# Group next to last ranked in the attention, and the last additions on VectorE, a group behind its scaled additions

**Trace summary.** One profiled execution on the slowest core, in us unless ns is written; L12 is line 12 of the kernel. 1 busy time (PEld: TensorE's weight loads), 2 busy tenths in 40 slices (PEclk: granted clock), 3 DMA queues, 4 the chain that ended last, 5 costly groups with the idle time before them and its releaser, 6 DMA issues. The chain is left out here.

```text
span 1925.7 us, 39053 instructions
## 1 busy us (share of the span) xinstructions
PE 1615.8 (84%) x12652; PEld 1198.1 (62%) x12668; DVE 1276.1 (66%) x3412; ACT 1207.2 (63%) x4191; POOL 766.4 (40%) x736
## 2 busy tenths in 40 slices
PE   4399999689999769999789966899649999849993
PEld 3355555379999636666588955445526666628992
DVE  5599999478888766677557746312346887745554
ACT  2189999089999547878657743333238878813443
POOL 2145555235555541212057836001331445443443
PEclk9799999689999879999989978899769999959996
DMA  3320000110000033333092020100035453342224
GB/s 128 73 109 1 1 1 1 34 45 2 1 1 2 28 99 84 94 89 89 24 299 93 1 88 21 74 0 1 0 109 148 117 160 108 91 159 63 63 60 145
DMA packets 65607, 130.29 MB, mean 68 GB/s; under 512 B 10638, under 2 KB 27073, under 8 KB 63289
## 3 DMA queue, kind: packets, MB, share of 16 engines
q1 hardware_dynamic: 55418, 106.96, 19.0%
q10 hardware_dynamic: 5616, 12.06, 1.9%
q0 software_dynamic: 4384, 8.89, 1.3%
HBM read 92.77 MB, written 52.53 MB: 75 GB/s over the span
## 5 line engine op out<-in xcount | busy, mean ns | idle before, releaser
L599 POOL TENSOR_TENSOR B_E<-B_E,B_r 128x512 f32<-128x512 f32 x256 | 268.0, 1047 | 263.9 <-DVE B_r L581 263.9
L1513 ACT ACTIVATE L_E<-L_sc,L_negm 128x128 f32<-128x128 f32 x1024 | 300.4, 405 | 111.8 <-DVE L_negm L1386 110.7
L593 ACT ACTIVATE B_E<-B_logits,B_m 128x32 f32<-128x32 f32 (+1 forms) x1792 | 364.3, 374 | 9.1 <-DVE B_m L562 8.1
L1386 DVE TENSOR_REDUCE L_negm<-L_sc 128x4 f32<-128x512 f32 x256 | 174.5, 684 | 80.4 <-PE L_sc L1618 71.4
L562 DVE TENSOR_REDUCE B_m<-B_logits 128x16 f32<-128x512 f32 (+1 forms) x256 | 172.6, 675 | 38.0 <-PE B_logits L553 30.7
L1616 PE MATMUL L_sc<-KS,L_QS 128*128 128x512 f32 x256 | 140.7, 550 | 57.4 <-DMA L_QS<-L_qsplit 37.8
L576 DVE TENSOR_REDUCE B_r<-B_E 128x16 f32<-128x512 f32 (+1 forms) x256 | 172.7, 675 | 2.5 <-POOL B_E L599 1.3
L1521 ACT ACTIVATE L_PT<-L_pt 128x512 f32<-128x512 f32 x256 | 167.0, 654 | 0.6 <-PE L_pt L1626 0.6
L551 PE MATMUL B_logits<-B_phihi,B_xhi 128*128 128x512 f32 x256 | 154.0, 601 | 5.1 <-DVE B_philo L538 2.5
L1626 PE MATMUL L_pt<-ident,L_E 128*128 128x128 f32 x1024 | 156.0, 275 | 1.6 <-ACT L_PT L1521 1.6
L1626 PEld LDWEIGHTS L_pt<-ident,L_E 128*128 128x128 f32 x1024 | 122.9, 141 | 23.8 <-ACT L_E L1513 2.1
(11 more groups left out here) (354 smaller groups left out, 3698.6 us busy)
## 6 DMA issues: line engine op xcount, KB each, us to landing
route_rows<-in_F_fill SPq DMA_DIRECT2D x33, 516.0 KB, 19.5
KS<-L_ksplit SPq DMA_DIRECT2D x192, 64.0 KB
L_QS<-L_qsplit SPq DMA_DIRECT2D x42, 256.0 KB
F_xg<-route_rows SPq DMA_DIRECT2D x71, 64.5 KB, 1.9
ew<-in_expert_w SPq DMA_DIRECT2D x1, 4096.0 KB, 15.5
L_cT<-in_ctxT SPq DMA_DIRECT2D x16, 256.0 KB, 4.4
L_ksplit<-L_khi SPq DMA_DIRECT2D x16, 256.0 KB, 2.0
L_ksplit<-L_klo SPq DMA_DIRECT2D x16, 256.0 KB, 2.3
```

The lines of the kernel that those rows point to most:

```text
L593: ins = nc.scalar.activation(e[:, cols], self.bank(k)[:, cols], ACT.Exp, bias=self.m[:, k % 4, g:g + 1])
L599: self.st.nc.gpsimd.tensor_tensor(e, e, self.r[:, k % 2, :].unsqueeze(2) .to_broadcast([128, self.ng, self.size]), ALU.mult).then_inc(self ...
L1386: nc.vector.tensor_reduce(negm[:, k % 4, :], sc[k % 2][:].rearrange("p (h k) -> p h k", h=NHG), AX.X, ALU.max, negate=True).then_inc(s["ma ...
L1513: ins = nc.scalar.activation(e[:, h * 128:(h + 1) * 128], sc[k % 2][:, h * 128:(h + 1) * 128], ACT.Exp, bias=negm[:, k % 4, h:h + 1])
```

**Timings so far.**

- median of three runs (lowest, highest): 1932.45 us (1932.33, 1938.41)
- the profiled execution, its own time: 1928.11 us
- its span in the trace: 1925.7 us
- TensorE busy in the span: 1615.8 us (84%)
- VectorE busy: 1276.1 us (66%)
- ScalarE busy: 1207.2 us (63%)
- GpSimd busy: 766.4 us (40%)
- start of the last stage in the span: 1700.12 us
- first and last scatter of routed rows in the last stage: 1712.08 us, 1731.70 us
- first and last scatter of results in the tile loop: 1745.38 us, 1893.42 us
- last addition on GpSimd: 1915.84 us

**Task.**

```python
def _L3_ffn_ref(x, gate_w, gate_b, w1, b1, w2, b2):
    flat = x.reshape(-1, D)
    logits = flat @ gate_w + gate_b
    topv, topi = lax.top_k(logits, TOP_K)                 # TOP_K = 2
    topw = softmax(topv)
    routing = zeros_like(logits).at[arange(T)[:, None], topi].set(topw)
    def body(acc, params):
        W1e, b1e, W2e, b2e, we = params
        h = gelu(flat @ W1e + b1e, approximate=False)
        return (acc + (h @ W2e + b2e) * we[:, None], None)
    final, _ = lax.scan(body, zeros_like(flat), (w1, b1, w2, b2, routing.T))
    return final
...
x = x + tanh(g_xattn[3]) * _L3_xattn_ref(_layernorm(x), ctx, ctx, mask, Wq, bq, Wk, bk, Wv, bv, Wo, bo)
x = x + tanh(g_ffn[3]) * _L3_ffn_ref(_layernorm(x), gate_w, gate_b, w1, b1, w2, b2)
```

**Modification.** In the last attention the row transpose of group 6 is now put in with group 7's work, and behind the last attention step come its logits on TensorE, the move of its rows on ScalarE, the completion of its rows on GpSimd, and, behind the statistics of group 7, all of its ranking steps on VectorE. The last stage ranks group 7 alone. It scatters group 6 as its first work on GpSimd, and then group 7. The bias products have one PSUM bank instead of two and stand in the tile loop's iterations 1 to 8 instead of ahead of it, on TensorE and on VectorE. At the end VectorE adds the two results of a group after the scaled additions of the next group, and GpSimd adds nothing.

```diff
@@ -1132,9 +1132,11 @@
             for use in ROUTE_PUT:
                 if n >= 2 and ROUTE_PUT[use] == w:
                     turn_of[use, n - 2] = len(turn_of)
-            if route and 0 < n < NG - 1 and w == NORMALISE:
+            if route and n and w == NORMALISE:
                 turn_of["rows", n - 1] = len(turn_of)
-    turn_of["out", NG - 1] = len(turn_of)
+    for use, m in (("logits", NG - 2), ("out", NG - 1), ("ranks", NG - 2)):
+        if route or use == "out":
+            turn_of[use, m] = len(turn_of)
 
     with Stage(nc, name) as st:
         xn = [st.sb(f"xn{u}", [128, GB, D]) for u in range(2)]
@@ -1325,6 +1327,8 @@
                     tail.gpsimd(g, n - 1, (n - 1) % 2)
                 if route and n >= 2:
                     route.scatter(g, n - 2, range(2, route.PUTS))
+            if route:
+                route.complete(g, NG - 2)
             tail.gpsimd(g, NG - 1, (NG - 1) % 2)
 
         @block.vector
@@ -1495,6 +1499,9 @@
             add_output(NG - 1)
             steps.need(add_constant(NG - 1))
             tail.vector(v, NG - 1, (NG - 1) % 2, steps, None)
+            for w in range(UG):
+                for half in range(2):
+                    route_part(NG - 2, w, half)
 
         @block.scalar
         def _(a):
@@ -1528,6 +1535,13 @@
                     a.wait_ge(s_qin[n % 2], 16 * 3 * (n // 2))
                 for i, part in enumerate((hi["q"], lo["q"])):
                     a.dma_start(split_d["q"][n % 2][i], part[:].bitcast(F32)).then_inc(s["q_put"], 16)
+
+            def move_rows(m):
+                t = turn_of["rows", m]
+                a.wait_ge(s["aux_full"], t + 1)
+                if m:
+                    a.wait_ge(s["aux_full"], turn_of["logits", m - 1] + 1)
+                nc.scalar.activation(xrT[:], aux[t % 2][:], ACT.Copy).then_inc(free(t), 1)
 
             put_q(0)
             a.wait_ge(s["q_put"], 32)
@@ -1544,13 +1558,11 @@
                     if n + 1 < NG and w == UPPER["q"] + 2:
                         put_q(n + 1)
                     if route and n >= 2 and w == 0:
-                        t = turn_of["rows", n - 2]
-                        a.wait_ge(s["aux_full"], t + 1)
-                        if n >= 3:
-                            a.wait_ge(s["aux_full"], turn_of["logits", n - 3] + 1)
-                        nc.scalar.activation(xrT[:], aux[t % 2][:], ACT.Copy).then_inc(free(t), 1)
+                        move_rows(n - 2)
             for k in range(NU - TURN, NU):
                 move(k)
+            if route:
+                move_rows(NG - 2)
 
         @block.tensor
         def _(t):
@@ -1675,7 +1687,11 @@
                 if k % 2:
                     attend(k - ATTEND - 1)
                     attend(k - ATTEND)
+            if route:
+                put_route("logits", NG - 2)
             output(NG - 1)
+            if route:
+                put_route("ranks", NG - 2)
 
 
 
@@ -2425,7 +2441,7 @@
     NT, NC = route.NT, TOPK * B
     ROWS = NC * S
     RG, RY = 6, 4
-    LAST = (NG - 2, NG - 1)
+    LAST = (NG - 1,)
 
     with Stage(nc, name) as st:
         xT = [st.sb(f"xnT{u}", [128, GD]) for u in range(2)]
@@ -2456,7 +2472,7 @@
         hb = [st.bank(f"h{u}") for u in range(2)]
         tb = [st.bank(f"t{u}") for u in range(2)]
         yb = [st.bank(f"y{u}") for u in range(2)]
-        initb = [st.bank("init"), xb]
+        initb = st.bank("init")
         s = {k: st.sem(k) for k in (
             "w_in", "w2_in", "c_in", "blk_in", "zeroed", "v_step", "rows_ps", "xT_done", "logits", "ranked", "diff", "exp",
             "G_ready", "GT_ps", "GT_ready", "etab_ready", "rtab_ready", "named", "xT_ps", "xs_ready", "h_ps", "h_ready",
@@ -2504,9 +2520,9 @@
         @block.gpsimd
         def _(g):
             nc.gpsimd.memset(blk[:], 0.0).then_inc(s["zeroed"], 1)
+            route.scatter(g, NG - 2)
             for m in LAST:
                 route.complete(g, m)
-            for m in LAST:
                 route.scatter(g, m)
 
             def bring(i):
@@ -2517,11 +2533,6 @@
 
             for i in range(NT):
                 bring(i)
-            for n in range(NG):
-                g.wait_ge(s["part_sum"], n + 1)
-                g.wait_ge(s["scaled"], n + 1)
-                cols = slice(n * GB, (n + 1) * GB)
-                nc.gpsimd.tensor_tensor(xgroup(p, n), yl[0][:, cols, :], yl[1][:, cols, :], ALU.add).then_inc(s["x_new"], 1)
 
         @block.vector
         def _(v):
@@ -2601,11 +2612,9 @@
             def initial(n):
                 v.wait_ge(s["init_ps"], n + 1)
                 xn = xgroup(p, n)
-                nc.vector.scalar_tensor_tensor(xn, initb[n % 2][:].rearrange("p (a d) -> p a d", a=GB), p.gate[:, gate:gate + 1], xn,
+                nc.vector.scalar_tensor_tensor(xn, initb[:].rearrange("p (a d) -> p a d", a=GB), p.gate[:, gate:gate + 1], xn,
                                                ALU.mult, ALU.add).then_inc(s["init_used"], 1)
 
-            for n in range(NG):
-                initial(n)
             split_x(0)
             split_x(1)
             for i in range(NT + 1):
@@ -2613,6 +2622,14 @@
                     split_x(i + 2)
                 if i:
                     move(i - 1)
+                if 1 <= i <= NG:
+                    initial(i - 1)
+            def total(n):
+                v.wait_ge(s["part_sum"], n + 1)
+                v.wait_ge(s["scaled"], n + 1)
+                cols = slice(n * GB, (n + 1) * GB)
+                nc.vector.tensor_tensor(xgroup(p, n), yl[0][:, cols, :], yl[1][:, cols, :], ALU.add).then_inc(s["x_new"], 1)
+
             v.wait_ge(s["init_used"], NG)
             for n in range(NG):
                 v.wait_ge(yl_in[n], 32)
@@ -2621,13 +2638,16 @@
                     ins = nc.vector.scalar_tensor_tensor(yl[0][:, b, :], yl[0][:, b, :], gsc[:, 0, b:b + 1],
                                                          p.X[:, b, :], ALU.mult, ALU.add)
                 ins.then_inc(s["part_sum"], 1)
+                if n:
+                    total(n - 1)
+            total(NG - 1)
 
         @block.scalar
         def _(a):
             a.dma_start(w2[:], d[name + "_w2"].rearrange("p e c o -> p e (c o)")).then_inc(s["w2_in"], 16)
-            for u in range(2):
-                a.wait_ge(s["rows_ps"], u + 1)
-                nc.scalar.activation(xT[u][:], hb[u][:], ACT.Copy).then_inc(s["xT_done"], 1)
+            for m in LAST:
+                a.wait_ge(s["rows_ps"], m - LAST[0] + 1)
+                nc.scalar.activation(xT[m % 2][:], hb[m % 2][:], ACT.Copy).then_inc(s["xT_done"], 1)
             a.wait_ge(s["diff"], 1)
             nc.scalar.activation(dif[:], dif[:], ACT.Exp).then_inc(s["exp"], 1)
             a.wait_ge(s["GT_ps"], 1)
@@ -2715,16 +2735,13 @@
                 ins.then_inc(s["y_ps"], 1)
 
             def initial(n):
-                if n >= 2:
-                    t.wait_ge(s["init_used"], n - 1)
-                nc.tensor.matmul(initb[n % 2][:], GT[:, n, :], blk[:], start=True, stop=True).then_inc(s["init_ps"], 1)
-
-            for n in range(NG):
-                initial(n)
+                if n:
+                    t.wait_ge(s["init_used"], n)
+                nc.tensor.matmul(initb[:], GT[:, n, :], blk[:], start=True, stop=True).then_inc(s["init_ps"], 1)
+
             t.wait_ge(s["etab_ready"], 1)
             t.wait_ge(s["w2_in"], 16)
             t.wait_ge(s["w_in"], 32)
-            t.wait_ge(s["init_used"], NG)
             turn_x(0)
             turn_x(1)
             PER = 8
```

**Estimate beforehand.** It took GpSimd's scatters to bound the last stage's start, TensorE the tile loop and GpSimd's additions the end. -10.1 + 4.2 + 6.3 - 1.4 = -1.0 us gave 1931.4 us, between 1926.0 and 1936.5.

**After the run.** New time over old: 0.9966, so close to no change.

The changed kernel takes 1921.09 us in the median of 22 runs (1915.63 to 1936.02), the kernel before 1930.64 us in 22 runs beside it. The medians lie 9.6 us apart; the ratio over all these runs, by which this document goes, is 0.9966 with a 95% interval of 0.9952 to 0.9979, so 6.5 us faster (4.1 to 9.3). Run once more on a chip beside other kernels it had a ratio of 0.9951 (0.9929 to 0.9973).

The account below looks back on a forecast made before the run.

Parts of the forecast that it names:

- (2): Attention's end: eighteen dependent VectorE steps after the last group's statistics make it end about 4.2 us later.
- (4): Kernel's end: additions on VectorE take 1.83 to 1.87 us a group instead of 1.26 + 0.75, saving 1.4 us over eight.
- (3): Tile loop: eight bias products at 0.85 us each on busy TensorE add 6.8, less perhaps 0.5, so 6.3 us.
- 1: Last stage's start to first expert tile: eight GpSimd scatters at 1.26 us each leave the path, saving about 10.1 us.
- 5: Tile loop's start: a slower clock rise, with no TensorE work right ahead, would add some 3 to 5 us, giving 1936 us.

**Why the prediction was wrong.**

Main cause of the measured outcome: the end of the kernel, not the ranking. An engine leaves a stage through a drain, an instruction that a timeline of work does not show; GpSimd's ended behind its last work in every stage. Its last drain took 8.48 us; it began only at GpSimd's last addition and held the last barrier 5.0 us beyond the arrival of SyncE, which waits for the stores. With the additions on VectorE, GpSimd is through with its work 24 us before the end, and the drain runs unseen. The additions' own pace gives 2.5 us more. The ranking's gain and the price of the bias products in the tile loop, 10.2 and 9.8 us, nearly cancel. Together the last stage goes from 225.6 to 217.7 us in the traces. The prediction had 1.0 us and no change that matters, 1931.4 us between 1926.0 and 1936.5; measured were 1921.09 us, and by the ratio to the kernel before 6.5 us less (4.1 to 9.3). Two of its steps failed in their mechanism, the end of the attention (2) and the end of the kernel (4), both because GpSimd's drain was not seen, and one in its size, the bias products (3).

1. *The scatters of routed rows set when the tile loop starts, and eight of them leave this path: 10.1 us.* Right: the first tile is read 10.2 us earlier in the last stage.

2. *The attention ends about 4.2 us later, for eighteen VectorE steps follow the last group's statistics.* Wrong: 0.0. From the attention's last reciprocal to the next stage's first work it is 12.40 us with and without the ranking, in all nine traces within 0.01. The steps are there, and VectorE ends 4.6 us later than before. But the stage was held by GpSimd. Its drain of 5.10 us ends 4.01 us behind its last instruction, the power of the last group's variance, and lies in what the trace shows as 4.95 us of idle time between that power and the next stage; VectorE's ranking ends 0.5 us before the drain. The prediction in effect took that idle time for the fixed price of a barrier behind whichever engine ends last.

3. *Eight bias products add 6.3 us to a loop in which TensorE is saturated.* The mechanism is right, the size was too small: 9.8 us. Half of the 1.7 us by which bias products followed one another at half the clock gave 0.85 us each; at full clock an iteration with one takes 3.38 us and one without 2.14, so about 1.23 each, and no iteration absorbed any. Among other products a bias product costs more than in a row of its like: the next product starts 1.05 us behind its start at full clock, and 2.00 at half. What makes up the rest of the 1.23 is open. With the bias products left out the loop took 158.4 us, as before the change, the last stage 208.4, and the kernel 1.0% less than before (ratio 0.9898, 0.9870 to 0.9926).

4. *At the end 1.4 us are saved.* Wrong by far: 7.3 us from the last scatter of results to the end. The pace was undervalued a little: the records of an addition and of the next scaled additions overlap, so a group takes 1.65 us instead of the 1.83 to 1.87 that the sum of the two gave. Above all the sum ended with the last addition. The 8.6 us from there to the end of the kernel were in effect taken as fixed, and 4.9 of them were GpSimd's drain. Two runs show this from both sides. With the changed kernel and one wait more, by which GpSimd leaves the stage behind VectorE's last addition, it is 8.8 us again. With the kernel before and a drain written ahead of GpSimd's additions, it is 3.6 us and the last stage is 4.6 us shorter, although the additions are where they were.

5. *If the clock rose later in the loop, with no TensorE work right ahead of it, 3 to 5 us more.* A late rise exists, and it is larger, but idle time ahead of the loop does not make it: with the bias products left out TensorE stood idle for 8.6 us ahead of the loop, and the clock rose 5.0 us behind the first transpose. In two of four traces with bias products in the loop's start it rose 18 and 28 us behind it, and the loop took 6 and 11 us more; there the first bias product began before the rise, in the two others behind it. It did not happen in the two profiled runs of the change as it stands, and with the bias products twenty iterations later, or left out, or ahead of the loop the rise came after 5 us each time.

The three errors, 4.2 us in the attention and 5.9 at the end against 3.5 in the loop, leave 6.6 us, which is the step from the predicted 1.0 to the 7.8 us of the traces within two tenths. That the forecast was not further off is luck: the error in the loop took back a third of the other two.

The Trainium skill says in "SBUF — State Buffer", section "Who interferes with whom", that a VectorE instruction with two inputs in SBUF contends with a GpSimd instruction that reads SBUF. The traces agree: in the kernel before, six of VectorE's 32 scaled additions, each beside one of GpSimd's additions of 1.30 to 1.33 us, lasted 1.34 to 1.36 us, and the other 26 0.34 to 0.35; in the changed kernel, with GpSimd idle, all 32 lasted 0.35 to 0.36 (shortest, median and longest in ns, before and after):

```profile
L2621 DVE SCALAR_TENSOR_TENSOR F_yl<-F_yl,F_gsc,X x32: 337/342/1355, 1899.7 to 1915.4; 128x128 f32<-128x128 f32 x32
...
L2638 DVE SCALAR_TENSOR_TENSOR F_yl<-F_yl,F_gsc,X x32: 346/351/359, 1905.9 to 1919.6; 128x128 f32<-128x128 f32 x32
```

Left open: with the additions alone moved to VectorE the last stage is 6.9 us shorter in the trace, with the drain out of the way, but the time fell by only 2.1 us (ratio 0.9989, 0.9975 to 1.0004), what the pace of the additions alone would give. With the ranking and the moved bias products alone, the additions left on GpSimd, the time rose (1.0024, 1.0006 to 1.0042); so the two halves of the change, timed each alone, do not add up to the whole. One of the late rises of the clock lay in that second run; what sets them is not settled either.

**What to carry to other kernels.**

Before the idle time between stages is taken for the price of a barrier, look for the drain of each engine among the instructions that leave the stage: the engine whose drain ends last decides, and its last instruction belongs as early as possible, or a drain of its own into a wait that it has anyway. Work that is moved out of a wait into a saturated loop costs its full time there, so the gain of emptying the wait has to be set against it at the loop's pace. And where stages ahead of the change vary by several microseconds from run to run, compare the stretches behind them, not the spans, and hold them against the times of many runs.

**What the runs showed of the hardware.**

- GpSimd's drain ended 4.01 us behind its last instruction in the attention, where 48 indirect DMAs lay ahead of it, and 7.16 to 7.18 behind 87 in the last stage. In the eight stages without an indirect DMA it ended 0.05 to 0.26 us behind the last instruction, also where it lasted 5.03 and 4.25 us, for there it began under work of that length. With a drain written behind the 87, the next one ended 0.07 us behind the last addition. So about 0.08 us for each indirect DMA is an estimate from two counts that fits every stage.
- The drain does its work only when the instruction is reached: with GpSimd idle for 19.7 us behind its last scatter, it still took 7.16 us.
- A scaled addition on VectorE that meets an addition on GpSimd takes about as long as that (1.35 us instead of 0.34); the next ones run at their own length again.
- TensorE's granted clock rose 4.7 to 5.4 us behind the loop's first transpose in seven of nine traces, whether TensorE had been at work with the bias products at half the clock for 14 us ahead of it (before the change) or idle for 7.8 us or more (after), and 17.7 and 28.5 us behind it in two. During the 13 us of bias products back to back it did not rise.
